# Candidates loaded in two halves, tokens on another queue, five warm-up matmuls fewer and a new order of products in the first tile

### What is the reference?

```python
W = weights[condition]
y = jnp.einsum('bct,bcd->bdt', x, W)

def _binary_diff_weight(w, base):
    d = w - base
    coeff = jnp.mean(jnp.abs(d))
    return base + coeff * jnp.sign(d)
W1 = _binary_diff_weight(w1, mean_w1)
W2 = _binary_diff_weight(w2, mean_w2)
W3 = _binary_diff_weight(w3, mean_w3)
gate = jnp.einsum('bsh,ih->bsi', y, W1)
up = jnp.einsum('bsh,ih->bsi', y, W3)
h = jax.nn.silu(gate) * up
return x + jnp.einsum('bsi,hi->bsh', h, W2)
```

### What was edited?

- `cond_w` comes in two halves of eight candidates with a semaphore each; ScalarE's copies wait for the first half alone, the first predicated copy also for the second.
- The tokens' load `itok` is issued from ScalarE's queue, not from SyncE's.
- x comes in four transfers of two groups, not two of four.
- `left` (the candidates being halved) lies elsewhere: half 0 in `hidden`, half 1 in the last quarter of `scratch`.
- 21 warm-up matmuls, not 26.
- mean_w1's first chunk has a semaphore of its own, so `early_high` does not wait for w1's.
- `early_base` runs the products with y's high part first and those with its low part after them, with a wait for each.
- ScalarE: `y_group(0)` and `(1)` and then `odd_blocks(1)`; `early_high(0)` and `y_copy(0)` earlier; `w1_signs(1)` before `early_read(1)`; `signs(0)` after `plain_high(2)`.
- VectorE: `early_low(0)` after two y groups; `t_add(0)` after all chunks; `absorb(0)` after `full(2)`.
- The gate's mean before the second `early_sign`'s first half, not its second.

```diff
-    WARM_UP = 26
+    WARM_UP = 21
...
-        left = [scratch[:, half * LEFT:(half + 1) * LEFT]
-                .rearrange("p (s g d) -> p s g d", s=CANDIDATES // 2, g=HG) for half in range(2)]
+        left = [place.rearrange("p (s g d) -> p s g d", s=CANDIDATES // 2, g=HG)
+                for place in (hidden[:, at:at + LEFT], scratch[:, 3 * LEFT:4 * LEFT])]
...
-            sp.dma_start(itok[:], cond).then_inc(itok_in, 16)
-            sp.dma_start(choices, cond_w).then_inc(choices_in, 16)
+            n = CANDIDATES // 2
+            sp.dma_start(choices[:, 0:n, :], cond_w[:, 0:n, :]).then_inc(choices_in[0], 16)
+            sp.dma_start(choices[:, n:2 * n, :], cond_w[:, n:2 * n, :]).then_inc(choices_in[1], 16)
...
-            for i in range(2):
-                g = slice(i * HG, (i + 1) * HG)
+            for i in range(4):
+                g = slice(2 * i, 2 * i + 2)
                 sp.dma_start(x_in[:, g, :], x_dram[:, g, :]).then_inc(x_loaded[i], 16)
...
-                sp.dma_start(ring[:, s], m1_flat[:, s]).then_inc(w1_in[c], 16)
+                sp.dma_start(ring[:, s], m1_flat[:, s]).then_inc(m1_first_in if c == 0 else w1_in[c], 16)
...
             def early_base(u):
+
                 pe.wait_ge(early_low_ready, u + 1)
                 for half in range(2):
+                    pe.wait_ge(y_high_ready, (half + 1) * HG)
+                    pe.wait_ge(y_copied, 1 if u == 0 else 3)
+                    dst = psum[:, BASE_BANKS[u] + half, :]
+                    for k in range(KT):
+                        n = slice(u * UNIT + k * P, u * UNIT + (k + 1) * P)
+                        b = half * KT + k
+                        nc.tensor.matmul(dst, w_high[:, 0, n], y_high[:, b, :], start=(k == 0), stop=False)
+                        nc.tensor.matmul(dst, w_low[:, 0, n], y_high[:, b, :], start=False, stop=False)
                     pe.wait_ge(y_low_ready, (half + 1) * HG)
-                    pe.wait_ge(y_copied, 1 if u == 0 else 3)
-                    whole(psum[:, BASE_BANKS[u] + half, :], 0, u * UNIT, half).then_inc(early_base_summed, 1)
+                    for k in range(KT):
+                        n = slice(u * UNIT + k * P, u * UNIT + (k + 1) * P)
+                        last = nc.tensor.matmul(dst, w_high[:, 0, n], y_low[:, half * KT + k, :], start=False,
+                                                stop=(k == KT - 1))
+                    last.then_inc(early_base_summed, 1)
...
                     else:
+                        if half == 0:
+                            mean(gate, CHUNKS)
                         pe.wait_ge(early_base_read, half + 1)
-                        if half == 1:
-                            mean(gate, CHUNKS)
...
+            nc.scalar.dma_start(itok[:], cond).then_inc(itok_in, 16)
...
-            for half in range(2):
-                odd_blocks(half)
-
-            for g in range(HG):
+            odd_blocks(0)
+            y_group(0)
+            y_group(1)
+            odd_blocks(1)
+            early_high(0)
+            y_group(2)
+            y_group(3)
+            y_copy(0)
+            for g in range(HG, GROUPS):
                 y_group(g)
-            early_high(0)
-            y_group(4)
-            y_group(5)
-            y_copy(0)
-            y_group(6)
-            y_group(7)
             early_high(1)
             y_copy(2)
             early_signs(0)
             w1_abs(0)
+            y_copy(4)
             early_signs(1)
             w1_abs(1)
-            y_copy(4)
             y_copy(6)
             early_read(0)
             for c in range(2, ACT_SUMS):
                 w1_abs(c)
+            w1_signs(1)
             early_read(1)
-            w1_signs(1)
-
-
-            signs(0)
...
             plain_high(2)
+            signs(0)
...
-            for g in range(HG):
-                y_group(g)
+            y_group(0)
+            y_group(1)
             early_low(0)
-            for g in range(HG, GROUPS):
+            for g in range(2, GROUPS):
                 y_group(g)
             for c in range(CHUNKS):
                 w1_absorb(c)
                 if c == 0:
                     early_low(1)
-                if c == 4:
-                    t_add(0)
-
-
-            absorb(0)
+
+            t_add(0)
+
             coefficient(gate, CHUNKS)
...
             full(2)
+            absorb(0)
             t_add(1)
```

More of the change, by code:

```diff
@@ L101, in adaln_ffn @@
         T_AT = at
+        at += CANDIDATES * C
+        LEFT = CANDIDATES // 2 * HG * C
+        left = [place.rearrange("p (s g d) -> p s g d", s=CANDIDATES // 2, g=HG)
+                for place in (hidden[:, at:at + LEFT], scratch[:, 3 * LEFT:4 * LEFT])]
         w1_diff = hidden[:, TILES * (TOKENS - UNIT):]
-        assert T_AT + 3 * PAIR <= TILES * (TOKENS - UNIT) + 2 * PAIR
-        LEFT = CANDIDATES // 2 * HG * C
-        left = [scratch[:, half * LEFT:(half + 1) * LEFT]
-                .rearrange("p (s g d) -> p s g d", s=CANDIDATES // 2, g=HG) for half in range(2)]
+        assert T_AT + 3 * PAIR <= TILES * (TOKENS - UNIT) + 2 * PAIR and at + LEFT <= TILES * (TOKENS - UNIT)
         early_sign_of = [buf[:].rearrange("p s n -> p (s n)")[:, 0:UNIT] for buf in (plain_w_high, plain_w_low)]
@@ L134, in adaln_ffn @@
         itok_in = sem("itok_in")
-        choices_in = sem("choices_in")
+        choices_in = [sem(f"choices_in{i}") for i in range(2)]
         diag_zeroed = sem("diag_zeroed")
-        x_loaded = [sem(f"x_loaded{i}") for i in range(2)]
+        x_loaded = [sem(f"x_loaded{i}") for i in range(4)]
+        m1_first_in = sem("m1_first_in")
         w1_in = [sem(f"w1_in{c}") for c in range(CHUNKS)]
@@ L354, in _ @@
                 pe.wait_ge(odd_placed, (g // HG + 1) * PER_GROUP // 2)
-                pe.wait_ge(x_loaded[g // HG], 16)
+                pe.wait_ge(x_loaded[g // 2], 16)
                 for k in range(KT):
@@ L634, in early_high @@
             def early_high(u):
-                act.wait_ge(w1_in[0], 32)
+                act.wait_ge(m1_first_in, 16)
                 nc.scalar.copy(w_high[:, 0, u * UNIT:(u + 1) * UNIT], ring[:, u * UNIT:(u + 1) * UNIT])\
@@ L748, in odd_blocks @@
                     nc.scalar.copy(mix_diag[s, groups, s], left[half][s, 0, :, :]).then_inc(odd_placed, 1)
+            nc.scalar.dma_start(itok[:], cond).then_inc(itok_in, 16)
             act.wait_ge(const_ready, 1)
             nc.scalar.activation(warm[:], mean_of[:, 0:1], ACT.Silu)
-            act.wait_ge(choices_in, 16)
+            act.wait_ge(choices_in[0], 16)
+            n = CANDIDATES // 2
             for half in range(2):
-                n = CANDIDATES // 2
                 nc.scalar.copy(left[half], choices[:, 0:n, :].unsqueeze(2).to_broadcast([P, n, HG, C]))\
@@ L865, in y_group @@
             def y_group(g):
+                half, t = g // HG, slice(g % HG * P, (g % HG + 1) * P)
                 dve.wait_ge(y_high_ready, g + 1)
-                half, t = g // HG, slice(g % HG * P, (g % HG + 1) * P)
                 nc.vector.tensor_tensor(y_low[:, half * KT:(half + 1) * KT, t],
@@ L880, in w1_absorb @@
                 s = chunk(c)
-                dve.wait_ge(w1_in[c], 32)
+                dve.wait_ge(w1_in[c], 16 if c == 0 else 32)
+                if c == 0:
+                    dve.wait_ge(m1_first_in, 16)
                 nc.vector.tensor_tensor(w1_diff[:, s], w1_diff[:, s], ring[:, s], ALU.subtract)\
@@ L1034, in split_itok @@
             def split_itok():
-                dve.wait_ge(itok_in, 16)
                 value = itok[:]
@@ L1052, in pick_mix @@
                 groups = slice(half * HG, (half + 1) * HG)
[L1053 to L1056, removed]
+                for level in range(BITS):
+                    n = CANDIDATES >> (level + 1)
+                    if level == 0:
+                        dve.wait_ge(left_copied, half + 1)
+                        dve.wait_ge(choices_in[1], 16)
                         upper = choices[:, n:2 * n, :].unsqueeze(2).to_broadcast([P, n, HG, C])
                     else:
-                        dve.wait_ge(mix_chosen, half * BITS + i)
+                        dve.wait_ge(mix_chosen, half * BITS + level)
                         upper = left[half][:, n:2 * n, :, :]
@@ L1062, in pick_mix @@
                         left[half][:, 0:n, :, :],
-                        bit[:, i, groups].unsqueeze(1).unsqueeze(3).to_broadcast([P, n, HG, C]),
+                        bit[:, level, groups].unsqueeze(1).unsqueeze(3).to_broadcast([P, n, HG, C]),
                         upper).then_inc(mix_chosen, 1)
@@ L1068, in pick_mix @@
                     s = slice(b * C, (b + 1) * C)
-                    nc.vector.tensor_copy(mix_diag[s, groups, s], left[half][s, 0, :, :])\
-                      .then_inc(even_placed, 1)
+                    nc.vector.tensor_copy(mix_diag[s, groups, s], left[half][s, 0, :, :]).then_inc(even_placed, 1)
             nc.vector.memset(mean_of[:], 1.0 / COUNT).then_inc(const_ready, 1)
```

(1 more changed line is left out.)

### What does the profiler show before the change?

One profiled execution on the slowest core, in us unless ns is written; L12 is line 12 of the kernel. 1 busy time (PEld: TensorE's weight loads), 2 busy tenths in 40 slices (PEclk: granted clock), 3 DMA queues, 4 the chain that ended last, 5 costly groups with the idle time before them and its releaser, 6 DMA issues.

```text
span 242.2 us, 2926 instructions
## 1 busy us (share of the span) xinstructions
PE 237.7 (98%) x1096; PEld 198.6 (82%) x1096; DVE 177.3 (73%) x214; ACT 135.7 (56%) x188; POOL 1.2 (0%) x5
## 2 busy tenths in 40 slices
PE   8999999999999999999999999999999999999994
PEld 8988888888888788888888888888888888888883
DVE  3989969989889789799999995796863452523053
ACT  5199978698999969985565641541423131322000
POOL 1000000000000000000000000000000000000000
PEclk9999999999999999999999999999999999999999
DMA  6999900467279846636522202020220660000044
GB/s 188 407 410 407 352 16 5 173 190 263 84 279 348 330 165 200 206 121 246 168 97 87 88 0 89 8 78 0 87 89 0 195 239 3 0 0 0 0 176 173
DMA packets 12190, 36.11 MB, mean 149 GB/s; under 512 B 1296, under 2 KB 1808, under 8 KB 12176
## 3 DMA queue, kind: packets, MB, share of 16 engines
q1 hardware_dynamic: 12176, 35.92, 42.2%
HBM read 33.82 MB, written 2.10 MB: 148 GB/s over the span
## 4 chain that ended last, share of the span: by engine, by line
PE 92%; DVE 3%; ACT 3%; DMA 1%; issue 0%; SPq 0%; DVEq 0%
PE psum L450 15%; PE psum L454 14%; PE psum L452 14%; PE psum L545 10%; PE psum L546 10%; PE psum L544 10%; PE psum L383 3%; PE psum L385 3%; PE psum L384 3%; DVE scratch L1061 2%; PE psum L410 2%; PE psum L430 2%; PE psum L411 2%; PE psum L431 2%; PE psum L432 2%; ACT y_high L616 1%
## 5 line engine op out<-in xcount | busy, mean ns | idle before, releaser
L544 PE MATMUL psum<-w_high,y_high 128*128 128x512 f32 x112 | 43.6, 389 | 0.0
L545 PE MATMUL psum<-w_low,y_high 128*128 128x512 f32 x112 | 43.6, 389 | 0.0
L546 PE MATMUL psum<-w_high,y_low 128*128 128x512 f32 x112 | 43.6, 389 | 0.0
L1030 DVE TENSOR_TENSOR y_low<-hidden,y_high 128x1024 fp32r<-128x1024 f32 x14 | 17.0, 1223 | 25.5 <-ACT y_high L740 25.3
L450 PE MATMUL psum<-y_high,w_high 128*128 128x512 f32 x88 | 34.4, 391 | 0.0
L740 ACT CAST y_high<-hidden 128x1024 fp32r<-128x1024 f32 x14 | 14.7, 1055 | 35.0 <-PE psum L546 35.0
L452 PE MATMUL psum<-y_low,w_high 128*128 128x512 f32 x88 | 34.3, 390 | 0.0
L454 PE MATMUL psum<-y_high,w_low 128*128 128x512 f32 x88 | 34.2, 389 | 0.0
L450 PE MATMUL psum<-y_high,plain_w_high 128*128 128x512 f32 x66 | 25.8, 391 | 0.0
L454 PE MATMUL psum<-y_high,plain_w_low 128*128 128x512 f32 x66 | 25.7, 389 | 0.0
L452 PE MATMUL psum<-y_low,plain_w_high 128*128 128x512 f32 x66 | 25.7, 389 | 0.0
(11 more groups left out here) (99 smaller groups left out, 412.0 us busy)
## 6 DMA issues: line engine op xcount, KB each, us to landing
ring<-in_m SPq DMA_DIRECT2D x34, 512.0 KB, 4.6
ring<-in_w SPq DMA_DIRECT2D x9, 512.0 KB, 3.8
hidden<-in_w SPq DMA_DIRECT2D x6, 512.0 KB, 13.3
scratch<-in_w SPq DMA_DIRECT2D x5, 512.0 KB, 3.7
hidden<-in_x SPq DMA_DIRECT2D x2, 1024.0 KB, 7.0
scratch<-in_x SPq DMA_DIRECT2D x1, 2048.0 KB, 9.8
out<-scratch SPq DMA_DIRECT2D x8, 256.0 KB, 2.0
hidden<-in_cond_w SPq DMA_DIRECT2D x1, 256.0 KB, 2.8
```

Source lines behind the costliest of these rows:

```text
L544: nc.tensor.matmul(dst, h_high, w_high[:, w_set, m], start=start, stop=False)
L545: nc.tensor.matmul(dst, h_high, w_low[:, w_set, m], start=False, stop=False)
L546: return nc.tensor.matmul(dst, h_low, w_high[:, w_set, m], start=False, stop=stop)
L1030: nc.vector.tensor_tensor(h_part(y_low, u), hidden_of(u).rearrange("p (h t) -> p h t", h=2), h_part(y_high, u).bitcast(F32), ALU.subtract)\
```

### How fast was the old version?

| | |
|---|---|
| time, median of 3 (lowest to highest) | 243.98 us (243.91 to 244.13) |
| the profiled execution's own time | 243.93 us |
| its span in the profile | 242.2 us |
| PE, DVE, ACT busy, share of the span | 98%, 73%, 56% |
| granted TensorE clock, mean | 0.999 |
| DMA, 6 to 24 us | 407 to 410 GB/s |
| cond_w issued; landed | 1.18; 3.99 us |
| first predicated copy starts | 5.19 us |
| blocks of groups 0 to 3 placed; of 4 to 7 | 8.81; 12.18 us |
| high parts of y written (ACT L616), first to last | 12.21 to 17.77 us |
| diff and sum of the last chunk end (DVE) | 30.20 us |
| the mean's matmul (PE L375) | 33.34 us |
| low parts of pair 3 end (DVE L982); its first product starts (PE L450) | 48.74; 49.09 us |

### What was expected?

The prediction took TensorE, busy from its first tile, to bound the kernel and the warm-up to limit the head; 1.3 to 1.4 us gained, less 0.15 given back, gave 242.8 us, range 242.3 to 243.5.

### Faster or slower?

The edit hardly moved the run time (-0.37%).

The changed kernel took 243.14 us (median of 13 executions, 242.60 to 243.80) against 244.03 us of the kernel before (13 executions, 243.88 to 244.22). The ratio is 0.9963 (95% interval 0.9956 to 0.9971): 0.9 us or 0.37% faster. So the trace shows more than the median gives: over the 13 executions the spans lie between 240.6 and 242.0 us, with a median of 241.3. The times range over 1.2 us where those of before range over 0.34.

What follows compares the result with a forecast made beforehand.

Steps and rivals of the forecast that it cites:

- the sum: Head: gains from fewer warm-up records and the vanished wait, 1.3 to 1.4 us together, first tile at about 15.55.
- the 0.15 us that the sum set aside: After the head: 0.15 us counted as given back at the mean and at pair 3 together.
- the step in the head: Before y's products: five fewer warm-up matmuls take ten records away, worth 1.05 to 1.15 us.
- the limit of the head: Before y's products: the warm-up itself limits, since the blocks for groups 0 to 3 lie ready at 8.81, before it ends.
- the visible wait: Before the first tile: TensorE's 0.25 us wait for ScalarE's copy of y goes, through ScalarE's new order and low parts last.
- The mean's place: Mean before the second sign products, reached at 30.1; ScalarE's last sum, ending at 30.56, may cost up to 0.4 us.
- 0.2 at pair 3: VectorE's low parts of pair 3, ending 48.74 for a product at 49.09, may cost up to 0.2 us.
- The way to slower: TensorE idles before y; its 64 records take 0.18, not 0.114 us: 4.2 us lost, 246.8 us; chance of slower 0.04.

### Why the prediction held, and which of its steps failed

**The outcome.** 243.14 us, inside the range of 242.3 to 243.5 and 0.34 above the 242.8 given as likeliest; faster, as forecast. The main cause: TensorE has no pause between its first tile and its last matmul (222.1 us in both traces), so the time follows the start of the first tile, which moved from 16.93 to 15.35 us. In the fastest execution all of it reached the end of the span (242.2 to 240.6), and the time fell by 1.3 us. In the median one 0.9 us did. That the sum came so near is in part luck: the first tile moved by 1.58 us where the sum had 1.3 to 1.4, and what the median gave back was not the 0.15 us that the sum set aside.

**The size of the step in the head was right, its reason only half.** The prediction called the warm-up the limit of the head and gave 1.05 to 1.15 us for ten records less. The start of y's products moved by 1.16 (9.37 to 8.21). The blocks came 0.70 us earlier (8.81 to 8.11), where the prediction had them come about as much earlier as the warm-up's end, so only 0.1 us of their lead was left. But the warm-up was not what held the first tile: with five warm-ups fewer and nothing else, y's products started at 8.96, the tile at 16.99, and the kernel took 244.19 us, ratio 1.0004 (0.9995 to 1.0014). ScalarE held it: it wrote no high part of y before 12.21, behind the blocks of both halves, and its copy that frees two banks ended at 16.8. Its rows in the kernel before:

```profile
11.57 0.61 ACT L748 COPY hidden<-scratch 32x128 f32<-32x128 f32 x2 [2.77 <-DVE scratch L1061]
12.21 2.06 ACT L616 CAST y_high<-psum 128x512 fp32r<-128x512 f32 x4
...
15.76 1.03 ACT L626 COPY scratch<-psum 128x1024 f32<-128x1024 f32 x1
```

The prediction credited the new order of ScalarE's work with the 0.25 us of the visible wait alone. Without the rest of the change none of the 1.58 comes through: the wait of 0.25 was only what was left of ScalarE's lag after a late start of the products, and it grew to 0.65 when they started earlier. Both had to move. In the changed kernel with all 26 warm-ups the tile started at 16.53 and the median was 243.47 us, so all the rest of the change gives 0.5 us without the shorter warm-up; the shorter warm-up alone gives nothing, and both together give 0.9.

**The mean's place.** The prediction saw a cost of up to 0.4 us there, and 0.2 at pair 3, and counted 0.15 for both. In the changed kernel neither waits: the mean's last input, a sum of VectorE's and not ScalarE's as the prediction feared (that ends at 29.33), ends at 29.89 for a matmul at 30.00. What it did not see is that the move is needed. With the mean back in its old place TensorE waited 0.69 us for pair 3's low parts and the kernel took 243.84 us, 0.7 us more. VectorE works without a gap from 31 us to pair 3 at 47, and it starts when the mean comes: there it is the second limit.

**The step that was missing: what the median gives back.** The sum took one trace for the kernel. Two things that the kernel before hid can now delay TensorE.

- A fetch of instructions beside a load. Five matmuls fewer shift one 16 KB fetch from 64.0 us to 67.9 or later, beside the load of mean_w3 issued at 68.1. In the seven traces with it there the issue of that load took 0.76 to 1.46 us and ended 0.37 to 0.38 us after the fetch each time; in the four with the fetch at 62.6 to 64.0 the issue took 0.43. So the fetch holds the issue back. The load itself took 6.4 to 6.7 us in three of the seven and 4.7 to 5.4 in the others, against 4.5 to 4.9 in the four: that the fetch also makes the load slow is likely and not shown. In the kernel before VectorE took the load up 1.4 us after it had landed (75.69 against 74.32); in the fastest execution of the changed one 0.7 us after; in the one where it took 6.7 us, VectorE waited 0.65 for it and TensorE 0.6. Five tiny matmuls that restore the program's length, and do no other work, brought the fetch to 62.6, the issue to 0.43, the load to 4.5 us and the median to 242.79, with an interval that overlaps that of the changed kernel. The Trainium skill, "Runtime: NRT & Kernel Launch", section "Instruction fetch mechanics", says that the sequencer fetches blocks of 16 KiB over a DMA queue of its own while it executes, at a cost that is mostly hidden. The size agrees with the 0.02 MB of the instruction row; here the cost reached SyncE's queue where an issue stood beside it. Why three of the seven loads took 1 us more than the others, and why the fetch moved by 5.4 us for warm-ups that take 1.1, no run shows.

**The way to slower.** The prediction gave 4% to TensorE falling back to the slow pace while idle before y. Idle times of 0.22 to 0.78 us did stand there in six traces, and y's 64 records took 7.38 us in each of them, as in the changed kernel's fastest execution, which had no idle time there. It did not happen. Its price was too low as well: the prediction read 0.18 us for a slow record off 11 records in a window of 2 us, a count that takes in the records cut by the window's edges. Their starts lie 0.213 us apart, so 64 of them would have cost 6.3 us and not 4.2.

**Suspects that fell.** With the tokens' load back on SyncE's queue the ratio was 0.9962, as with it on ScalarE's (0.9963). With x in two transfers it was 0.9968 (0.9958 to 0.9979). Neither shows an effect by itself. The split of the candidates was not undone alone; its share in the earlier blocks is read from the trace only.

### What carries over to other kernels?

When one engine is busy to the end, its first real work sets the time; find out what holds that start by asking what would hold it next, since a wait of 0.25 us in the trace can be what is left of a longer lag. Price a step in the head only together with the slack of each later meeting point (here the mean and pair 3), and move the producer's start with it. And where a change takes the slack out of several meeting points, expect the median to give less than the best trace, and look at more than one trace, and at which of the executions was traced.

### What was not expected of the hardware?

- Float32 matmuls of one column by one column leave two records each like the full ones, but 22 of them took 0.69 us, 0.03 each, where y's records take 0.114.
- The 4 KB of tokens took 2.3 us to land from ScalarE's queue with the candidates' load issued beside it, and 1.6 us from the head of SyncE's queue.
